# A decoder layer: another key projected from split halves, two fills exchanged, weight sums taken in pairs of terms

## The edit

Key 5 joins keys 6 and 7: it is split in halves, projected with 12 matmuls, copied out by rows and transposed in group 2. It moves from the fill of group 0 to that of group 1, and value 5 from group 1 to group 0; their loads change places with them, and value 5's high halves now stand ahead of the copies of key 4 and of the turned rows on ScalarE. The sums of weight row-block 0 are made in two pairs of terms, in groups 0 and 1, rather than all four ahead of group 0, and that block is transposed in group 2 rather than 1. On VectorE the bias and maximum of group 0 come before key 5's low halves. Apart from this, value 1's high halves go ahead of own exponentials 4 and 5 on ScalarE, and its second low half goes ahead of own maximum 6 on VectorE.

```diff
--- before.py
+++ after.py
@@ -51,14 +51,14 @@
 WSTEPS = NK + 1
 WARM_START, WARM_ROWS, WARM_QUERY, WARM_END = 10, 4, 2, 1
 
-FILL = {0: [("key", 5)], 1: [("value", 5)], 2: [("key", 6)], 3: [("value", 6)], 4: [("key", 7)], NG: [("value", 7)]}
+FILL = {0: [("value", 5)], 1: [("key", 5)], 2: [("key", 6)], 3: [("value", 6)], 4: [("key", 7)], NG: [("value", 7)]}
 
 
 BASES_BEHIND = {("out", 0): 1, ("query", 2): 2, ("query", 4): 3}
-SUMMED = {i: (i // 2, range(i % 2 * NK // 2, (i % 2 + 1) * NK // 2)) for i in range(2, NG)}
-TURNED = {1: 0, 4: 1, 6: 2, 7: 3}
-SPLIT_KEYS = (6, 7)
-KEY_TURNED = {3: 6, 5: 7}
+SUMMED = {i: (i // 2, range(i % 2 * NK // 2, (i % 2 + 1) * NK // 2)) for i in range(NG)}
+TURNED = {2: 0, 4: 1, 6: 2, 7: 3}
+SPLIT_KEYS = (5, 6, 7)
+KEY_TURNED = {2: 5, 3: 6, 5: 7}
 
 
 def matrix_order():
@@ -87,8 +87,8 @@
     for i in range(NG):
         fill = FILL.get(i, [])
         order += [("query", i)] * (i != 1) + [m for m in fill if m[0] == "value" and m[1] == NG - 2]
-        order += [m for m in fill if m[0] == "key"] + ([("out", i - 1)] if i >= 2 else [])
-        order += [("value", 5), ("query", 1), ("out", 0)] if i == 0 else [("value", NG - 1)] if i == NG - 1 else []
+        order += [m for m in fill if m[0] == "key"] + ([("out", i - 1)] if i >= 1 else [])
+        order += [("value", 5), ("query", 1)] if i == 0 else [("value", NG - 1)] if i == NG - 1 else []
     order.remove(("out", NG - 2))
     return order + [("out", NG - 2), ("out", NG - 1)]
 
@@ -426,11 +426,11 @@
                 own_exps(2)
                 kT_out(1)
                 own_exps(3)
+                hi(("value", 1), 0)
                 own_exps(4)
-                hi(("value", 1), 0)
+                hi(("value", 1), 1)
                 own_exps(5)
                 kT_out(2)
-                hi(("value", 1), 1)
                 own_exps(6)
                 kT_out(3)
                 hi(("value", 2), 0)
@@ -450,12 +450,14 @@
                 hi(("value", 4), 0)
                 hi(("value", 4), 1)
                 values_out(3)
+                hi(("value", 5), 0)
+                hi(("value", 5), 1)
                 kT_out(4)
                 rows_out(2)
                 values_out(4)
-                hi(("value", 5), 0)
                 qT_out(0)
-                hi(("value", 5), 1)
+                hi(("key", 5), 0)
+                hi(("key", 5), 1)
 
                 for i in range(1, NG):
                     exps(i - 1, (0, 1))
@@ -463,8 +465,6 @@
                         heads_hi(i - 2)
                     exps(i - 1, (2, 3))
                     if i == 1:
-                        kT_out(5)
-                    if i == 2:
                         values_out(5)
                     if i == 4:
                         values_out(6)
@@ -663,9 +663,9 @@
                 own_max(5)
                 own_probsT_out(3)
                 lo(("value", 1), 0)
+                lo(("value", 1), 1)
                 own_max(6)
                 own_probsT_out(4)
-                lo(("value", 1), 1)
                 own_add(7)
                 own_probsT_out(5)
                 own_reduce(7)
@@ -698,22 +698,26 @@
                 nc.vector.tensor_scalar(mean_square[:], square[:], meanvar[:, 1, 1:2], EPS, ALU.mult, ALU.add).then_inc(s_ln[1], 1)
                 dve.wait_ge(s_rms, 1)
                 nc.vector.tensor_scalar(attn[:], norm[:], rstd[:, 1:2], rms[:], ALU.mult, ALU.mult).then_inc(s_ln[1], 1)
+                lo(("value", 5), 0)
+                lo(("value", 5), 1)
+                dve.wait_ge(s_madd, 1)
+                make_bias(0)
                 dve.wait_ge(s_ln[1], 8)
                 nc.vector.tensor_scalar(norm[:], x1[:], meanvar[:, 1, 0:1], rstd[:, 1:2], ALU.subtract, ALU.mult).then_inc(s_ln[1], 1)
                 dve.wait_ge(s_ln[1], 9)
                 nc.vector.tensor_tensor(x[:], x1[:], norm[:], ALU.add).then_inc(s_resid, 1)
-                dve.wait_ge(s_madd, 1)
-                make_bias(0)
-                sum_weights(0)
-                lo(("value", 5), 0)
-                lo(("value", 5), 1)
+                sum_weights(*SUMMED[0])
+                bias_max(0)
+                lo(("key", 5), 0)
+                lo(("key", 5), 1)
                 dve.wait_ge(s_valid, 1)
 
                 for i in range(1, NG):
-                    bias_max(i - 1)
+                    if i >= 2:
+                        bias_max(i - 1)
                     make_bias(i)
+                    sum_weights(*SUMMED[i])
                     if i >= 2:
-                        sum_weights(*SUMMED[i])
                         heads_lo(i - 2)
                     inverse_sums(i - 1)
                     normalise(i - 1)
@@ -721,12 +725,12 @@
                         filled = ("value", 6) if i == 3 else ("key", 5 + i // 2)
                         lo(filled, 0)
                         lo(filled, 1)
-                    if i == 4:
+                    if i in (2, 4):
                         weights_lo(TURNED[i])
                     if i < NG - 1:
                         lo(("out", i - 1), 0)
                         lo(("out", i - 1), 1)
-                        if i in (1, 6):
+                        if i == 6:
                             weights_lo(TURNED[i])
                     else:
                         lo(("value", NG - 1), 0)
@@ -838,7 +842,8 @@
                 def turn_key(g):
                     n = SPLIT_KEYS.index(g)
                     pe.wait_ge(s_krows, n + 1)
-                    pe.wait_ge(s_wlo, n + 1)
+                    if n >= 1:
+                        pe.wait_ge(s_wlo, n)
                     turn(keyTurnPS, attn).then_inc(s_krturn, 1)
 
                 def turn_rows(n, src, ready, count):
@@ -1005,7 +1010,7 @@
                     pe.wait_ge(s_w, WSTEPS * (o + 1))
                     if o >= 1:
                         pe.wait_ge(s_wlo, o)
-                        pe.wait_ge(s_kTout, SPLIT_KEYS[min(o, 2) - 1] + 1)
+                    pe.wait_ge(s_kTout, SPLIT_KEYS[min(o, 2)] + 1)
                     turn(weightTurnPS, wsum[:, o % WSUM, :]).then_inc(s_wturn, 1)
 
 
@@ -1042,15 +1047,15 @@
 
                 pe.wait_ge(s_rows, 2)
                 project(("query", 0), range(DC))
-                project(("key", 5), AB)
+                project(("value", 5), AB)
                 scores(0)
-                project(("key", 5), CD)
+                project(("value", 5), CD)
                 for i in range(1, NG):
                     project(("query", i), range(DC))
                     if i in KEY_TURNED:
                         turn_key(KEY_TURNED[i])
                     if i == 1:
-                        project(("value", 5), AB)
+                        project(("key", 5), AB)
                     else:
                         project_out(i - 2, AB)
                     turn_probs(i - 1)
@@ -1058,7 +1063,7 @@
                         turn_weights(TURNED[i])
                     scores(i)
                     if i == 1:
-                        project(("value", 5), CD)
+                        project(("key", 5), CD)
                     else:
                         project_out(i - 2, CD)
                     weigh_values(i - 1)
```

## What the kernel has to compute

```python
# per sequence: x is 128 x 512, ctx is 128 x 512
x = x + self_attn(layernorm(x), w_qkv, w_o)            # 32 heads of 16, 8 key/value heads, causal
def cross(h, kv):                                      # 32 heads of 128: 8 groups of 4 here
    h = rmsnorm(h) * ln_weight
    q, k, v = h @ w_q.T, kv @ w_k.T, kv @ w_v.T        # w_*: 4096 x 512
    s = softmax(where(mask, q k^T + position_bias, -inf))
    return hidden + (s v) @ w_out.T                    # w_out: 512 x 4096
x = x + cross(layernorm(x), ctx)
W = sum_k alphas[k] * bases[k]                         # 4 terms of int8 signs, 512 x 512
x = x + layernorm(x) @ W.T
```

## The kernel as it stood

| | |
|---|---|
| time, median of 3 | 159.35 us (159.03 to 160.01) |
| profiled execution | 159.33 us; span of the slowest core 157.6 us (cores 156.5 to 157.6) |
| granted TensorE clock | 0.998 to 1.000 on every core |
| busy in the span: PE, DVE, ACT | 152.4 (97%), 119.0 (76%), 91.2 us (58%) |
| shares of the chain that ended last | PE 90%, DMA 6%, DVE 1% |
| PE busy in 62.00 to 68.00 and in 68.00 to 79.00 | 6.00 of 6.00 and 11.00 of 11.00 us |
| DVE busy in the same stretches | 4.89 and 8.15 us |
| load behind query 0 in the ring (key 5) | issued at 46.47, landed 10.3 us later |
| issue to landing of a matrix in 38 to 75 us | 8.3 to 12.8 us |

### Profiler output for the unedited kernel

How to read it: one execution, slowest core, us unless ns; L and a number is a source line. 1 busy time by engine, 2 the same in 40 slices (tenths; PEclk the granted TensorE clock), 3 DMA queues, 4 the chain that set the end, 5 groups by cost and what they waited for, 6 DMA issues and landing times.

```text
span 157.6 us, 2866 instructions; the slowest of 8 cores (156.5 to 157.6 us)
## 1 busy us (share of the span) xinstructions
PE 152.4 (97%) x1094; PEld 133.6 (85%) x1094; DVE 119.0 (76%) x191; ACT 91.2 (58%) x222; POOL 4.5 (3%) x14
## 2 busy tenths in 40 slices
PE   7969999999999999999999999999999999999992
PEld 7954688898867798999998898898898999988992
DVE  1342455798899979777696995996997959997972
ACT  3102418979898614438397297297293955699110
POOL 2100000000010030000000000000000000000010
DMA  5999999999999999999999999999999910000001
GB/s 148 161 304 371 360 333 318 337 339 339 324 296 327 359 328 336 287 328 353 339 320 353 321 294 351 342 345 322 344 333 285 289 42 6 0 0 0 0 4 67
DMA packets 9757, 40.60 MB, mean 258 GB/s; under 512 B 1296, under 2 KB 3600, under 8 KB 5648
## 3 DMA queue, kind: packets, MB, share of 16 engines
q1 hardware_dynamic: 9744, 40.42, 78.5%
HBM read 40.15 MB, written 0.26 MB: 256 GB/s over the span
## 4 chain that ended last, share of the span: by engine, by line
PE 90%; DMA 6%; DVE 1%; SPq 1%; issue 0%; DVEq 0%
PE psum L817 32%; PE psum L795 10%; PE psum L797 10%; PE psum L796 10%; PE psum L780 8%; DMA raw<-in_own_q 6%; PE psum L962 5%; PE psum L805 5%; PE psum L1000 4%; PE psum L865 2%; PE psum L883 1%; PE psum L945 1%; PE psum L952 1%; PE psum L946 1%; PE psum L989 1%; DVE x L754 1%
## 5 line engine op out<-in xcount | busy, mean ns | idle before, releaser
L512 DVE TENSOR_TENSOR split_lo<-raw,split_hi 128x1024 fp32r<-128x1024 f32 x36 | 43.2, 1232 | 5.4 <-ACT split_hi L339 5.4
L339 ACT ACTIVATE split_hi<-raw 128x1024 fp32r<-128x1024 f32 x36 | 36.5, 1050 | 0.0
L817 PE MATMUL psum<-xT,raw 128*128 128x128 f32 x256 | 29.9, 275 | 0.0
L817 PEld LDWEIGHTS psum<-xT,raw 128*128 128x128 f32 x256 | 29.5, 192 | 0.3
L817 PE MATMUL psum<-ctx,raw 128*128 128x128 f32 x192 | 23.2, 276 | 0.0
L817 PEld LDWEIGHTS psum<-ctx,raw 128*128 128x128 f32 x192 | 22.3, 192 | 0.4 <-issue 0.3
L390 ACT ACTIVATE xprobs<-xprobs,xnmax 128x128 f32<-128x128 f32 x32 | 12.5, 393 | 17.1 <-DVE xnmax L566 17.1
L348 ACT ACTIVATE probs<-probs,nmax 128x128 f32<-128x128 f32 x32 | 12.5, 391 | 6.3 <-DVE nmax L536 6.2
L795 PE MATMUL psum<-split_hi,cT_hi 128*128 128x512 f32 x36 | 15.4, 427 | 0.0
L796 PE MATMUL psum<-split_lo,cT_hi 128*128 128x512 f32 x36 | 14.3, 396 | 0.0
L797 PE MATMUL psum<-split_hi,cT_lo 128*128 128x512 f32 x36 | 14.2, 395 | 0.0
(11 more groups left out here) (128 smaller groups left out, 243.5 us busy)
## 6 DMA issues: line engine op xcount, KB each, us to landing
raw<-in_key SPq DMA_DIRECT2D x8, 1024.0 KB, 13.0
raw<-in_query SPq DMA_DIRECT2D x8, 1024.0 KB, 11.6
raw<-in_out SPq DMA_DIRECT2D x8, 1024.0 KB, 10.0
raw<-in_value SPq DMA_DIRECT2D x7, 1024.0 KB, 12.8
pos<-in_pos SPq DMA_DIRECT2D x8, 256.0 KB, 11.5
raw<-in_own_q SPq DMA_DIRECT2D x2, 512.0 KB, 9.2
raw<-in_value SPq DMA_DIRECT2D x2, 512.0 KB, 10.8
raw<-in_own_out SPq DMA_DIRECT2D x1, 1024.0 KB, 11.9
```

What stands on the lines that cost most here:

```text
L339: nc.scalar.activation(half_of(split_hi, PLACE[m] % SPLIT, half), half_of(raw, slot(m), half), ACT.Copy).then_inc(s_hi, 1)
L512: nc.vector.tensor_tensor(half_of(split_lo, PLACE[m] % SPLIT, half), half_of(raw, slot(m), half), half_of(split_hi, PLACE[m] % SPLIT, half ...
L817: ins = nc.tensor.matmul(dst[:, h * P:(h + 1) * P], weights, rows[:, c, :], start=c == 0, stop=c == DC - 1)
```

## Forecast, written ahead of the run

TensorE, busy 152.4 of 157.6 us, was taken to bound the kernel. Saved work of -0.6 us and a new wait of +1.1 us summed to +0.5 us, so 159.8 us, 80% range 159.0 to 160.8.

## Measured

Run time went up by 1.0%.

| | before | changed |
|---|---|---|
| time, median | 159.58 us (6 runs) | 161.57 us (4 runs) |
| ratio, with its 95% interval | | 1.0105 (1.0064 to 1.0147) |
| profiled execution | 159.33 us | 161.73 us |
| mean of the 8 cores' spans in it | 157.0 us | 157.8 us |
| longest span in it | 157.6 us | 159.3 us |

The account below looks back on a forecast made before the run.

Parts of the forecast that it names:

- The wait for the normalised probabilities: Group 0, before the transposes: VectorE's list of 7.4 us against TensorE's 6.4 us makes TensorE wait 1.0 to 1.2 us.
- The saving: On TensorE: key 5 costs 3.25 instead of 3.57 us, -0.3; value 1's earlier halves and the like, -0.3; -0.6 in all.
- The other way to be slower: Value 5's high halves ahead of the turned rows' copy: landing 4 us later holds query 0 over 2 us, to about 162.
- its likeliest case: Value 5's load lands at 56.8, early enough for query 0; time 159.8 us, chance of within 1% 0.85.
- The step that failed: Whole kernel: the sum of +0.5 us on TensorE was taken as the change in time, with no term outside the spans.

## Afterwards

### Why the prediction was wrong

It forecast 159.8 us, half a microsecond slower, with 159.0 to 160.8 as its range; 161.57 us was measured, a ratio of 1.0105.

**The main cause.** Run again beside 19 runs of the kernel before, the change cost 1.35 us in the mean: 0.46 of it in the longest span (0.64 in the mean core), and 0.88 between the end of the spans and the end of the time. The span part is 1.2 us of new wait on TensorE less 0.6 us saved. The other part is a load of instructions. Splitting key 5 makes TensorE's list 16 records shorter, and the last 16 KB load of instructions, which used to start 4.5 to 5.2 us ahead of the end of every core's span, now starts behind it, in the tail.

Time minus longest span was 1.66 to 1.83 us in each of 57 runs of kernels with the long list, and 1.97 to 2.80 in the 31 runs of kernels with the short one on chips with a full granted clock. Eight idle matmuls (16 records) taken from the kernel before, and nothing else, also raised it: from 1.67 to 1.76 us to 1.90 to 2.53 on one chip, and from 1.68 to 1.83 to 1.70 to 2.25, in part only, on another. As many added to the changed kernel put the load back ahead of the end on all 8 cores, and the difference was 1.66 to 1.83 us in 18 runs. Those two chips ran at a lowered clock, so the time that this gives back was not measured, and the size of the effect of the length alone, 0.1 to 0.4 us in the mean there, falls short of 0.88.

That the time waits for this load fits its end. In each of the five profiles where the slowest core has it on record, the measured time is the latest end of such a load on any core, counted from the start of that core's span, less 0.31 or 0.32 us, whether the load took 0.9 or 1.3 us. The Trainium skill, page "Runtime: NRT & Kernel Launch", section "Instruction fetch mechanics", says that an engine's instructions are fetched in blocks of 16 KiB and that the cost of crossing such a boundary is "one DMA tail-bump, mostly hidden". The trace agrees on the 16 KB; here it was hidden inside the span, and went with 0.6 to 0.9 us in the mean of each kernel at the full clock where it fell behind its end.

**The wait for the normalised probabilities** was forecast at 1.0 to 1.2 us, because VectorE's list behind the scores of group 0 (7.4 us) is longer than TensorE's until the transposes (6.4 us). Right: the list took 7.3 us, TensorE waited 1.0 to 1.1 us on all 8 cores, and with the four weight terms put back ahead of the scores the wait was gone and the mean core 1.23 us faster.

**The saving** of 0.6 us (0.3 for key 5's cheaper projection, 0.3 for value 1's earlier halves) was right as a sum: with the wait gone, the mean core's span was 0.59 us under that of the kernel before. From query 0 to the end of the span it was 0.26 us under, close to the 0.3 of key 5. The rest lies ahead of query 0. There value 2's products took 4.30 us on five of eight cores of the kernel before and 4.01 on the others, and with value 1's halves moved alone none took more than 4.01: 0.2 us in the mean. What is left, 0.1 to 0.2 us, was not told apart.

**The other way to be slower** was value 5's halves holding the copy of the turned rows if the load landed late. The forecast had 10.3 us from issue to landing from one core, where the 8 cores of the kernel before show 10.3 to 12.6. In two profiles of the changed kernel value 5's load took 11.0 to 13.2 and 12.1 to 13.7 us, and from 12.8 us on it held query 0, on 1 and on 3 cores, by 0.3 to 1.2 us. With value 5's halves moved behind the copy the wait is gone and the mean core is 0.24 us faster, but the time's ratio, 1.0086 against 1.0100, doesn't tell it from nothing. The forecast priced it at nothing in its likeliest case.

**The step that failed** is a silent one: that the time moves as the cores' spans do. The forecast added 0.5 us of span to the measured time, and so put at nothing, without a reason, any change in what lies between the longest span and the time, which was 1.7 us. That part rose by 0.6 us in the mean of the four runs behind the 161.57 us, and by 0.88 in the four run again. The span's 0.5 us stands against 0.46 measured on the longest span and 0.64 on the mean core. Two more things stand in the distance to 161.57 us: the base, which had been 159.35 us in three runs and was 159.58 in six, and, as far as one profile shows it, the luck of the slowest core, which had waited 2.5 us for its first loads, and the other cores at most 1.5.

**A repair that failed as well:** with the weight terms behind the normalising rather than ahead of the scores, TensorE waited 0.5 us for key 5's turned copy in the next group, and the mean core's span was 0.08 us above that of the kernel before instead of 0.59 below. Its ratio was 1.0039; the part outside the spans, 0.89 us above the kernel before, weighs more in that than the new wait. On the slowest core of the changed kernel VectorE stood idle for 2.85 us just ahead of the scores; with all four terms there it was done before the scores came, and no wait was made, neither there nor behind the urgent step.

### What to carry to other kernels

When a filler moves on a helper engine, add up that engine's whole list between the bottleneck's last product and its next need, and compare it with the bottleneck's own list between the same two points: the difference is the wait, to about a tenth of a microsecond here. Put deferrable work into the helper's idle time ahead of the product, and keep copies that the bottleneck needs ahead of work that waits for a load. And where a change makes the bottleneck engine's list shorter or longer, compare the time minus the longest span and the place of the last instruction load as well: with the wait mended, a span 0.6 us shorter still gave a time 0.3 us longer, within the noise of these runs.

### What the runs showed of the hardware

The part of a kernel's time that lies outside its spans can grow with fewer instructions. With 16 of 1094 TensorE records less, the last 16 KB instruction load moved from 4.5 to 5.2 us ahead of the span's end to behind it, and that part rose from 1.7 us to between 2.0 and 2.8 us. In the five profiles where the slowest core has that load on record, the time is the latest end of such a load less 0.31 or 0.32 us. That the load's place goes with the length of the list is shown, by idle matmuls added and taken away; that the time waits for it is read from this fit; why it is waited for at the end is not in the records.

The 1 MB load in one place of the ring landed 10.3 us after its issue on the core that the page of the kernel before shows, but 10.3 to 12.6 us over its 8 cores, and 11.0 to 13.2 and 12.1 to 13.7 us over those of two profiles of the changed kernel: a margin read from one core is smaller on eight.
